# Graph layer 1 on one core: loop terms moved from VectorE to TensorE, a low half moved from VectorE to GpSimd, one-hots moved ahead of values

### What is the reference?

```python
def conv(z, W, b):
    h = z @ W
    msg = h[src] * norm[:, None]          # norm = dis[src] * dis[dst]
    return segment_sum(msg, dst, num_segments=n) + b

z = relu(conv(layernorm(x), W1, b1))
z = conv(z, W2, b2)
x = x + z / max(norm(z), 1e-12)
x = x + ffn(layernorm(x))                 # 8 experts, top 2
```

### What was edited?

Three things move. VectorE no longer adds the self loops to a block's sum (`take_sums`): ScalarE makes a diagonal matrix of the block's loop factors, TensorE multiplies it with the block's f32 rows into the same PSUM sum, and ScalarE scales the sum from PSUM directly. VectorE no longer writes the low half of a block's product (`low2`): ScalarE leaves an f32 copy of the scaled product in SBUF, and GpSimd subtracts the high half from it. And in VectorE's order the two halves of the next block's first one-hots stand ahead of the two products of `values`.

```diff
+        loop_diag = tiles2[:, near_cols:near_cols + 2 * P].rearrange("p (r n) -> p r n", r=2)
+        product_now = tiles2[:, near_cols + 2 * P:near_cols + 2 * P + D]
...
# GpSimd
+            def low2(b):
+                gate(pool, high2_made, b + 1)
+                nc.gpsimd.tensor_tensor(half2(1, b), product_now, half2(0, b), ALU.subtract).then_inc(parts2_made, 1)
+            with pool.Fori(0, (NB - 1) // 2, 1) as i:
+                for r in range(2):
+                    low2(2 * i + r)
+            low2(NB - 1)
...
# ScalarE, keep_slots
                 nc.scalar.activation(scaled_loops[:, one], loops[:, one], ACT.Identity, bias=row_scale[:, one], scale=row_scale[:, one]).then_inc(loops_scaled, 1)
+                gate(act, loops_scaled, 2 * b + 1)
+                if not first:
+                    gate(act, cells_used, BATCHES * b)
+                nc.scalar.activation(loop_diag[:, par], ident[:], ACT.Copy, scale=scaled_loops[:, one]).then_inc(loops_scaled, 1)
...
# ScalarE, scale_agg
-                gate(act, sums_taken, b + 3)
+                gate(act, cells_used, BATCHES * b + 2 * BATCHES)
                 gate(act, agg_turned, b + 1)
-                nc.scalar.activation(z_now, acc_block(b), ACT.Copy, scale=dis_unscaled[:, bass.ds(b, 1)]).then_inc(agg_scaled, 1)
+                nc.scalar.activation(z_now, psSum[r], ACT.Copy, scale=dis_unscaled[:, bass.ds(b, 1)]).then_inc(agg_scaled, 1)
...
# ScalarE, keep_product
+                gate(act, parts2_made, b + 2)
+                nc.scalar.activation(product_now, psM_now[r], ACT.Copy, scale=scale2[:, one])
                 nc.scalar.activation(half2(0, b), psM_now[r], ACT.Copy, scale=scale2[:, bass.ds(b, 1)]).then_inc(high2_made, 1)
...
# TensorE, aggregate
-                    pe.wait_ge(sums_taken, d + (NB * layer + 1))
                     if layer == 0:
                         pe.wait_ge(parts2_made, d + 1)
+                    else:
+                        pe.wait_ge(sums_taken, d + (NB + 1))
+                if layer == 0 and q == BATCHES - 1:
+                    pe.wait_ge(loops_scaled, 2 * d + 2)
+                    nc.tensor.matmul(psSum[dr], loop_diag[:, dr], acc_block(d), start=False, stop=False, skip_group_check=True)
...
# VectorE
-            def take_sums(d, dr):
-                gate(dve, cells_used, BATCHES * d + 2 * BATCHES)
-                gate(dve, loops_scaled, d + 1)
-                v.scalar_tensor_tensor(acc_block(d), acc_block(d), scaled_loops[:, bass.ds(d, 1)], psSum[dr], ALU.mult, ALU.add).then_inc(sums_taken, 1)
-            def low2(b, r):
-                gate(dve, high2_made, b + 1)
-                v.scalar_tensor_tensor(half2(1, b), psM_now[r], scale2[:, bass.ds(b, 1)], half2(0, b), ALU.mult, ALU.subtract).then_inc(parts2_made, 1)
...
# VectorE, block_hots
                 cell_hots(d, dr, 1, 1)
-                if not first:
-                    take_sums(d - 1, 1 - dr)
...
                 cell_hots(d, dr, 3, 1)
+                if not last:
+                    cell_hots(d + 1, 1 - dr, 0, 0)
+                    cell_hots(d + 1, 1 - dr, 0, 1)
                 if bucket:
                     values(d + 2, 0)
                     values(d + 2, 1)
-                if not last:
-                    cell_hots(d + 1, 1 - dr, 0, 0)
-                    cell_hots(d + 1, 1 - dr, 0, 1)
-                if not first:
-                    low2(d - 1, 1 - dr)
                 if bucket:
                     hit(d + 2)
```

More of the change, by code:

```diff
@@ L290, in build @@
         near = tiles2[:, 0:near_cols].bitcast(BF16).rearrange("p (c s t) -> p c s t", c=CG, t=2)
-        assert near_cols <= 1200
+        loop_diag = tiles2[:, near_cols:near_cols + 2 * P].rearrange("p (r n) -> p r n", r=2)
+        product_now = tiles2[:, near_cols + 2 * P:near_cols + 2 * P + D]
+        assert near_cols + 2 * P + D <= 1200
         z_now = tiles2[:, 1200:1200 + D]
@@ L912, in take_cells, with scale_agg @@
                 nc.scalar.copy(cells[q].rearrange("p t n -> p (t n)"), ps[:, 2 * r:2 * r + 2, :].rearrange("p a n -> p (a n)")[:, 0:CELLS * P]).then_inc(cells_ready, 1)
-            def scale_agg(b):
-                gate(act, sums_taken, b + 3)
+            def scale_agg(b, r):
+                gate(act, cells_used, BATCHES * b + 2 * BATCHES)
                 gate(act, agg_turned, b + 1)
-                nc.scalar.activation(z_now, acc_block(b), ACT.Copy, scale=dis_unscaled[:, bass.ds(b, 1)]).then_inc(agg_scaled, 1)
+                nc.scalar.activation(z_now, psSum[r], ACT.Copy, scale=dis_unscaled[:, bass.ds(b, 1)]).then_inc(agg_scaled, 1)
             def cut_agg(b, r):
@@ L948, in block_cells @@
                     if q == 0 and not first:
-                        scale_agg(d - 1)
+                        scale_agg(d - 1, 1 - dr)
                     if q == 1 and slots_of_next:
@@ L968, in _ @@
             block_cells(NB - 1, 0, (NB - 3) // 2, bucket=False, slots_of_next=False, last=True)
-            scale_agg(NB - 1)
+            scale_agg(NB - 1, 0)
             cut_agg(NB - 1, 0)
@@ L1429, in _ @@
             dve.sem_inc(first_added, 2)
-            dve.sem_inc(sums_taken, 2)
+            dve.sem_inc(sums_taken, 2 + NB)
             dve.sem_inc(parts2_made, 2)
@@ L1779, in _ @@
             v.tensor_copy(left_i[:], psLeft).then_inc(left_known, 1)
-            take_sums(NB - 1, 0)
-            low2(NB - 1, 0)
+            dve.wait_ge(parts2_made, 2 + NB)
             def hots(to, k, r, b):
```

### What did one profiled run look like?

How to read it: one execution, slowest core, us unless ns; L and a number is a source line. 1 busy time by engine, 2 the same in 40 slices (tenths; PEclk the granted TensorE clock), 3 DMA queues, 4 the chain that set the end, 5 groups by cost and what they waited for, 6 DMA issues and landing times.

```text
span 2708.7 us, 65114 instructions
## 1 busy us (share of the span) xinstructions
PE 2459.9 (91%) x20499; PEld 2058.8 (76%) x20500; DVE 1644.1 (61%) x3440; ACT 875.3 (32%) x1921; POOL 263.7 (10%) x210
## 2 busy tenths in 40 slices
PE   2883999999999999999999999949999999999998
PEld 2883878787787878778898898837777777777776
DVE  8999899999999999972333333443333333333333
ACT  1555555555555555451111111112222222222221
POOL 0000000000000000000022102221112112112112
PEclk9996999999999999999999999969999999999999
DMA  4000222222222222226677777751221212222211
GB/s 129 0 0 8 86 92 87 92 87 91 85 92 87 90 86 92 87 93 185 201 231 231 218 213 231 232 177 28 31 31 32 33 31 33 32 31 33 32 31 24
DMA packets 188127, 251.15 MB, mean 93 GB/s; under 512 B 25236, under 2 KB 184195, under 8 KB 187575
## 3 DMA queue, kind: packets, MB, share of 16 engines
q1 hardware_dynamic: 160096, 216.84, 25.5%
q0 software_dynamic: 20352, 26.26, 5.7%
q10 hardware_dynamic: 7596, 6.94, 0.7%
HBM read 131.14 MB, written 119.46 MB: 93 GB/s over the span
## 4 chain that ended last, share of the span: by engine, by line
PE 66%; DVE 17%; issue 12%; DVEq 2%; DMA 1%; ACT 1%; SPq 0%; ACTq 0%; POOLq 0%
PE ps L1180 25%; PE ps L1360 18%; PE ps L1377 11%; PE ps L1150 3%; DVE hid L1607 3%; PE ps L1369 3%; DVE late L1651 2%; DVE late L1613 2%; DVE late L1638 2%; PE ps L1162 2%; PE ps L1197 2%; DVE w L1520 1%; DVE late L1619 1%; DVE w L1521 1%; PE ps L1350 1%
## 5 line engine op out<-in xcount | busy, mean ns | idle before, releaser
L1180 PE MATMUL ps<-w 128*128 128x256 f16 x4802 | 592.0, 276 | 13.6 <-issue 13.6
L1180 PE MATMUL ps<-acc,w 128*128 128x256 f16 x4802 | 541.9, 273 | 6.0 <-DMA w<-cells 6.0
L1180 PEld LDWEIGHTS ps<-acc,w 128*128 128x128 f16 x4802 | 470.4, 99 | 60.1 <-issue 6.7
L1180 PEld LDWEIGHTS ps<-w 128*128 128x128 f16 x4802 | 457.9, 99 | 72.5 <-issue 13.9
L1360 PE MATMUL ps<-w,tiles 128*128 x1696 | 507.9, 452 | 2.9 <-DVE hid L2047 2.2
L1360 PEld LDWEIGHTS ps<-w,tiles 128*128 128x128 f32 x1696 | 322.1, 190 | 156.3 <-issue 5.6
L912 ACT CAST w<-ps 128x896 f16<-128x896 f32 x343 | 310.0, 904 | 308.9 <-PE ps L1162 291.6
L1651 DVE TENSOR_TENSOR late<-late,w 128x1792 bf16<-128x1792 bf16 (+1 forms) x392 | 377.5, 984 | 6.8 <-PE ps L1162 3.7
L2047 DVE TENSOR_TENSOR hid<-hid,ps 128x684 f32<-128x684 f32 x106 | 91.9, 867 | 320.8 <-PE ps L1369 294.4
L754 POOL DMA_INDIRECT expert_lists<-late,pos_i x98 | 98.0, 1000 | 1708.0 <-DVE pos_i L1989 1680.2
L1162 PE MATMUL ps<-late 128*128 128x128 bf16 x2401 | 198.0, 221 | 54.6 <-DVE late L1651 47.9
(11 more groups left out here) (251 smaller groups left out, 2711.3 us busy)
## 6 DMA issues: line engine op xcount, KB each, us to landing
cells<-w SPq DMA_DIRECT2D x343, 224.0 KB, 1.9
w<-cells SPq DMA_DIRECT2D x343, 224.0 KB, 3.2
tiles<-expert_lists SPq DMA_DIRECT2D x106, 130.0 KB, 2.1
w<-rest_rows SPq DMA_DIRECT2D x49, 128.0 KB, 3.1
acc<-in_x SPq DMA_DIRECT2D x1, 6144.0 KB
late<-in_x SPq DMA_DIRECT2D x48, 128.0 KB, 2.4
out_rows<-late ACTq DMA_DIRECT2D x48, 128.0 KB, 3.3
w<-in_w SPq DMA_DIRECT2D x23, 237.0 KB, 2.9
```

Of the source, the lines that this page charges most:

```text
L1180: mm = nc.tensor.matmul(psSum[dr], cells[q][:, c], of[:, part, q * CELLS + c], start=q == 0 and c == 0 and part == 0, stop=q == BATCHES - ...
```

### What were the times without the change?

| | |
|---|---|
| time, median of 3 runs | 2706.68 us (2706.05 to 2706.98) |
| profiled execution, its own time | 2710.48 us |
| its span in the trace | 2708.7 us |
| TensorE matmul (PE) busy | 2459.9 us, 91% |
| TensorE weight load (PEld) busy | 2058.8 us, 76% |
| VectorE (DVE) busy | 1644.1 us, 61% |
| ScalarE (ACT) busy | 875.3 us, 32% |
| GpSimd (POOL) busy | 263.7 us, 10% |
| from 300 to 700 us: PE, DVE, ACT, POOL busy | 364.67, 370.04, 205.58, 0.00 of 400 us |

### What was predicted before the run?

The prediction took the TensorE-VectorE hand-over cycle as the bound: 0.80 us saved less 0.75 us later start leaves -0.05, plus 0.48 us GpSimd contention gives +0.43 us a block, 20 us over 46 blocks: 2726 us, range 2694 to 2745.

### Faster or slower?

Change in run time: +0.77%.

| | before | after |
|---|---|---|
| median | 2706.83 us (4 runs, 2706.05 to 2710.88) | 2729.07 us (4 runs, 2724.97 to 2731.14) |
| ratio | | 1.0077 (95% interval 1.006 to 1.0095) |
| span of the profiled execution | 2708.7 us | 2727.1 us |

A forecast was written before the change was run, and what follows sets the result against it.

The forecast's parts named there:

- Reading the cycle: First layer's blocks: TensorE's stretch plus VectorE's stretch make the cycle; two operations leave VectorE's, 0.80 us a block together.
- TensorE's added product hidden in its wait: TensorE's product with the diagonal, half of four passes taking 1.03 us, falls mostly into its 1.0 us wait for one-hots.
- The later start: VectorE's one-hots need ScalarE's kept slots, where values needed only the sums; VectorE starts about 0.75 us later.
- GpSimd beside VectorE: GpSimd's subtraction and VectorE's two-operand one-hots or hits block each other, at least 0.48 us a block.
- The other outcome that was named: GpSimd's subtraction doesn't delay VectorE, slots arrive early, 0.4 us stays saved a block; faster by over 0.2%: chance 0.25.

### Why the prediction came near, and which of its terms were off

The measured 2729.07 us lies 3 us from the 2726 us forecast. In part that is luck: the time lost by VectorE's later start was sized too small, a gain from TensorE's clock was left out of the sum, and the two errors have opposite signs.

**The cause of the slowdown.** A block is a cycle: TensorE's stretch up to the summed slots, then VectorE's stretch up to the one-hots that TensorE waits for. The new order moves the start of VectorE's stretch from the summed slots, which `values` need, to ScalarE's copy of them, which the one-hots need. VectorE's wait grew from 0.94 us in the usual block to 1.90, and the usual block from 19.26 to 19.90 us. With `values` put back ahead of the one-hots, and all else as changed, the kernel took 2682.26 us instead of 2729.07; with the order alone changed, the kernel before went from 2706.02 to 2750.43 us. The order is the main cause, at 44 to 47 us. The other two parts together give back about half of it: the loops on TensorE 24.4 us, the low half on GpSimd nothing.

**Reading the cycle: right.** VectorE and TensorE wait for each other in turn, so what is taken out of VectorE's stretch comes off the block one for one. With the loops on TensorE as the only change, the usual block went from 19.26 to 18.88 us, 0.38 us less where 0.40 was forecast for one operation. The kernel went from 2706.02 to 2681.66 us, 24.4 us less. Of this 46 x 0.38 = 17.5 us are the shorter blocks; the drops of TensorE's clock went too.

**TensorE's added product hidden in its wait: right.** It was put at half of 1.03 us and takes 0.65 us a block. With the loops on TensorE as the only change, TensorE's wait for one-hots fell from 1.00 to 0.35 us, and the block became shorter all the same.

**The later start: the sign right, the size too small.** The prediction took 0.75 us. In the block of the trace before that it was read from, VectorE started at 606.55 us, and the recorded end of ScalarE's copy, at 607.21, is 0.66 us behind that; so only 0.09 us were left between that end and VectorE's start, and no row was given for them. After the change VectorE started 0.33 us behind that end, and its wait grew by 0.96 us. The trace before has a price near this one: ScalarE's own next operation on the same value, 11.4 / 44 = 0.26 us idle behind the copy (waits from 250 to 1150 us):

```profile
ACT late L879 <- ACT late L877: 11.4, 44, 0.3
```

The missed 0.21 us is 10 us over 46 blocks.

**GpSimd beside VectorE: right that it delays, and the size near.** The prediction charged 0.48 us a block, VectorE's own time for this operation, as a lower bound, with no row of GpSimd behind it; VectorE's product lost 0.45 us (1.53 instead of 1.08 for the hits, or 2.54 instead of 2.10 for the pair of `values`). When the same subtraction ran beside VectorE's reduction, which reads one operand, the reduction stayed at 1.28 us and the kernel took 2705.33 us, 23.7 less. With these sizes the block's sum is -0.38 - 0.39 + 0.96 + 0.45 = +0.64 us, as measured.

The Trainium skill's page SBUF — State Buffer, under "Who interferes with whom", says that a VectorE instruction with two SBUF inputs contends with a GpSimd instruction that reads SBUF, that a reduction doesn't, and that the one which issues first makes the other wait. The trace agrees with the first two, and in the changed kernel with the third: GpSimd's record is 1.57 us long where VectorE's product had begun first, and 0.64 us where its own had. With `values` first it began 0.92 us into a VectorE product of 1.08 us and was recorded as 0.66 us, so there the longer record did not show.

**The clock: left out.** In seven blocks of the trace before, TensorE was granted 0.50 (1.2 GHz) for about 3 us, and each such block took 1.65 us longer. The changed kernel has no such block from 300 to 1100 us, which gives back 7 x 1.65 = 11.6 us in the profiled executions. This hid the mis-sized start: 46 x 0.64 = 29.4 us, less 11.6, is 17.9 us, where the prediction had 46 x 0.43 = 20 us. The drops were there in the two kernels without the loops on TensorE (the one before and the one with the order alone changed) and absent in the four with them. What in those four ends them was not isolated. The stretch looked at came right behind two waits of TensorE, 1.00 us for one-hots and 0.68 us for the next, but every block before has these two waits and only seven a drop. In the changed kernel the first is still 1.02 us; the second is 0.28 us there and in the other three without drops, and 0.68 with the order alone changed. A product is also added to TensorE's work in all four.

**The other outcome that was named**, about 2688 us, needed slots that come early and a GpSimd that doesn't delay VectorE. Neither held.

### What carries over to other kernels?

Before an operation is moved ahead in an engine's order, compare what each of the two operations waits for: here the one that waits for a copy of a result started 0.96 us later than the one that waits for the result itself. Work moved to GpSimd is not free by itself: here it cost VectorE 0.44 to 0.45 us a block beside products that read two SBUF operands, more than the 0.39 us it saved, and nothing beside a reduction, where one added wait placed it. A change in several parts should be timed part by part: here one part gained 24 us, one nothing, and one lost 44. `values` first together with the subtraction beside the reduction was not run; 46 x 0.44 us off the 2682.26 us measured with `values` first would make about 2662 us, an estimate.

### What did the runs show that was not expected?

- From the recorded end of a small ScalarE copy to the start of the VectorE operation that it released passed 0.33 us, and to the next ScalarE operation that waits for it 0.26 us. From the end of TensorE's summed slots, which the profile models, to VectorE's start it was about 0.15 us.
- Of a GpSimd subtraction of 128x256 elements recorded as 0.64 us, VectorE lost 0.45 us, not the whole. GpSimd's own record overstates the loss where it is held up: 1.57 us in every other block, 0.64 in the rest, at the same loss for VectorE.
- TensorE fell to half clock for about 3 us in seven blocks of the kernel before, though none of its usual waits there is longer than about 1.0 us. Each such block took 1.65 us longer, 11.6 us in all.
